# A graph-attention kernel: order of VectorE's value weighing, score sums and first scans inside a batch of edges

**Trace summary.** One profiled execution on the slowest core, in us unless ns is written; L12 is line 12 of the kernel. 1 busy time (PEld: TensorE's weight loads), 2 busy tenths in 40 slices (PEclk: granted clock), 3 DMA queues, 4 the chain that ended last, 5 costly groups with the idle time before them and its releaser, 6 DMA issues.

```text
span 5433.0 us, 111542 instructions
## 1 busy us (share of the span) xinstructions
PE 4577.1 (84%) x21799; PEld 3445.1 (63%) x21800; DVE 4163.7 (77%) x9780; ACT 2529.9 (47%) x6983; POOL 2860.4 (53%) x3099
## 2 busy tenths in 40 slices
PE   5989999999979899999998889999999973149980
PEld 3457777777744677777777447777777752136750
DVE  4569999999978799999998878999999988500018
ACT  0146666666610566666665016666666643212210
POOL 2157777777601677777775127777777731220004
PEclk9989999999999899999999999999999985569995
DMA  4468888888733788888886448888888853322114
GB/s 154 148 218 249 249 251 248 252 252 248 232 119 135 242 246 252 253 245 255 251 248 191 141 146 248 255 252 250 253 250 253 252 169 104 117 65 95 63 58 133
DMA packets 579713, 1092.53 MB, mean 201 GB/s; under 512 B 116077, under 2 KB 377629, under 8 KB 579632
## 3 DMA queue, kind: packets, MB, share of 16 engines
q0 software_dynamic: 246976, 814.13, 47.7%
q1 hardware_dynamic: 325456, 271.02, 16.9%
q10 hardware_dynamic: 7200, 6.56, 0.3%
HBM read 969.02 MB, written 122.43 MB: 201 GB/s over the span
## 4 chain that ended last, share of the span: by engine, by line
PE 32%; DVE 32%; issue 22%; POOL 6%; DMA 5%; DVEq 3%; ACT 1%; SPq 0%; POOLq 0%; ACTq 0%
DVE s_W L1505 9%; PE psA L1140 8%; PE psQ L1084 7%; PE psQ L1056 5%; POOL s_ring L878 5%; PE psQ L609 4%; DMA s_ring<-kv_dram,s_idxb 3%; PE psA L623 2%; PE psT L623 2%; DVE s_prod L1425 2%; DVE s_prod L1431 1%; DVE psA L1518 1%; DVE s_M L1482 1%; PE psA L1127 1%; DVE s_F L1480 1%
## 5 line engine op out<-in xcount | busy, mean ns | idle before, releaser
L878 POOL DMA_INDIRECT s_ring<-kv_dram,s_idxb x2640 | 2552.7, 967 | 982.7 <-issue 752.2
L1140 PE MATMUL psA<-s_W,s_G 128*128 128x272 f32 x5280 | 1488.8, 407 | 101.0 <-DVE psA L1518 95.3
L1084 PE MATMUL psQ<-s_qring,s_OH 128*128 128x264 f32 x5280 | 1460.1, 402 | 47.8 <-DVE s_prod L1431 26.0
L1084 PEld LDWEIGHTS psQ<-s_qring,s_OH 128*128 128x128 f32 x5280 | 944.9, 193 | 200.8 <-issue 57.9
L1140 PEld LDWEIGHTS psA<-s_W,s_G 128*128 128x128 f32 x5280 | 903.4, 191 | 244.3 <-issue 140.1
L1425 DVE TENSOR_TENSOR s_prod<-psQ,s_ring 128x1024 f32<-128x1024 f32 x660 | 802.7, 1216 | 266.5 <-PE psQ L1084 127.9
L1505 DVE TENSOR_TENSOR s_W<-s_ring,s_PP 128x256 f32<-128x256 f32 x2640 | 945.1, 420 | 32.1 <-PE psA L1140 10.2
L925 ACT ACTIVATE s_G<-s_iota_r,s_ndl 128x128 f32<-128x128 f32 x2640 | 880.0, 391 | 10.8 <-PE psA L1064 10.7
L1440 DVE TENSOR_REDUCE s_alpha<-s_prod 128x32 f32<-128x1056 f32 x660 | 826.9, 1253 | 27.8 <-DVE s_prod L1431 0.7
L978 ACT ACTIVATE s_acc<-psA x1320 | 518.2, 393 | 568.7 <-PE psA L1127 544.7
L940 ACT ACTIVATE s_OH<-psG 128x512 f32<-128x512 f32 x660 | 394.1, 597 | 611.8 <-PE psG L1073 600.5
(11 more groups left out here) (234 smaller groups left out, 4422.1 us busy)
## 6 DMA issues: line engine op xcount, KB each, us to landing
s_qring<-qx_dram SPq DMA_DIRECT2D x1320, 132.0 KB
s_ring<-kv_dram,s_idxb POOLq DMA_INDIRECT x2640, 3.8
qx_dram<-s_ring POOLq DMA_DIRECT2D x75, 521.0 KB, 4.4
kv_dram<-s_ring POOLq DMA_DIRECT2D x75, 512.0 KB, 3.2
s_G<-qx_dram SPq DMA_DIRECT2D x75, 257.0 KB, 2.8
s_res<-res_dram SPq DMA_DIRECT2D x165, 64.5 KB
slots_dram<-s_prod POOLq DMA_DIRECT2D x16, 512.0 KB, 9.6
s_ring<-in_w SPq DMA_DIRECT2D x16, 512.0 KB, 4.7
```

The source lines that it names most:

```text
L878: pool.indirect_dma_start(kv[:, an.r, t, :], None, kv_dram, bass.IndirectOffsetOnAxis(ap=idxb[:, an.r, t:t + 1], axis=0)).then_inc(kv_in[a ...
L1084: last = pe.matmul(psQ[:, j, 0:QW], OH[:, j, :], qring[:, 2 * x.i + h, :], start=True, stop=True)
L1140: last = pe.matmul(here, G[:, q.r, q.i * J + j, :], W[:, q.half, j, :, :].rearrange("p h w -> p (h w)"), start=False, stop=True, skip_grou ...
```

**Timings so far.**

| what | value |
|---|---|
| time, median of 3 runs | 5448.13 us (5444.53 to 5448.14) |
| time of the profiled execution | 5436.4 us, of which the span 5433.0 us |
| TensorE matmul busy | 4577.1 us (84% of the span) |
| VectorE busy | 4163.7 us (77%) |
| GpSimd busy | 2860.4 us (53%) |
| ScalarE busy | 2529.9 us (47%) |
| mean granted TensorE clock | 0.937 of full speed |
| chain that ended last | PE 32%, DVE 32%, issue 22%, POOL 6%, DMA 5% |

**Reference program.**

```python
def transformer_conv(x, src, dst, edge_attr, p, heads, d):
    q = (x @ p['Wq'] + p['bq']).reshape(n, heads, d)
    k = ...; v = ...; e = (edge_attr @ p['We']).reshape(-1, heads, d)
    kj = k[src] + e
    vj = v[src] + e
    alpha = jnp.einsum('ehd,ehd->eh', q[dst], kj) / jnp.sqrt(d)
    m = jax.ops.segment_max(alpha, dst, num_segments=n)
    ex = jnp.exp(alpha - m[dst])
    denom = jax.ops.segment_sum(ex, dst, num_segments=n)
    w = ex / (denom[dst] + EPS)
    out = jax.ops.segment_sum(w[:, :, None] * vj, dst, num_segments=n)
    ...
    return beta * xr + (1.0 - beta) * out

h = transformer_conv(layernorm(x), ..., p1)
h = transformer_conv(h, ..., p2)
h = transformer_conv(h, ..., p2)
x = x + h
x = x + mixture_of_experts(layernorm(x))
```

**Modification.** VectorE runs the same instructions in another order, and no other engine's program changes. In groups 0, 2 and 3 of a batch `weigh` comes ahead of `reduce_scores`; in group 1 it stays behind `maxima_4`. `maxima_1` of a batch moves from the end of that batch's group 3 to group 0 of the next batch, between `edge_term` and `weigh`.

```diff
                         edge_term(quad(i))
+                        if i == 0:
+                            maxima_1(batch(-1))
+                        if i != 1:
+                            weigh(quad(i - LQ))
                         reduce_scores(quad(i))
                         if i == 1:
                             maxima_4(batch(-1))
-                        weigh(quad(i - LQ))
-                        if i == 1:
+                            weigh(quad(i - LQ))
                             rescale(batch(-1))
-                        if i == QB - 1:
-                            maxima_1(batch(0))
```

**After the run.** Run time went up by 2.7%.

The changed kernel takes 5594.26 us (median, 5593.57 to 5595.86) where the kernel before takes 5446.33 us (5442.73 to 5448.14): a ratio of 1.0273, 95% interval 1.0255 to 1.0291. It is slower by 148 us, 0.90 us in each of 165 batches. The forecast was 5630 us, between 5550 and 5690.

The account below looks back on a forecast made before the run. The prediction took one chain alternating between VectorE and TensorE, about 21.1 us a batch, as the bound; its terms, 0.85 and 0.25 us, sum to 1.1 us in 165 batches, about 180 us, giving 5630 us, range 5550 to 5690.

Parts of the forecast that it names:

- First term: End of group 3: the later sum of scores stalls TensorE's transpose 0.85 us a batch, holding back the next scores.
- Second term: Group 0: first scans (0.95 us) delay the maxima's second part, scores start about 0.5 us sooner; net 0.25 us a batch.
- the rest of the reordering: Everything in the batch beyond the two terms: the prediction took no other stage to be touched and added nothing.
- The prediction's way to a faster kernel: VectorE's idle 0.61 and 0.22 us ahead of scores are recovered: half a microsecond saved a batch, about 5365 us; chance of faster 0.04.
- the moved scans are the whole cost: Rival set up for the experiments: the first scans' move causes all the loss; putting them back gives about 5446 us.
- each swap costs a third: Rival set up for the experiments: weighing first costs a third of the loss in each of groups 0, 2 and 3.

**Why the prediction was right, and by how much its terms were off.**

**What decided the time.** The change moved work on a chain that passes between VectorE and TensorE once in each batch of 16 tiles. The main cause of the slowdown of 148 us is that the sum of the scores of the batch's last group now stands behind a weighing of 1.34 us, while TensorE needs that sum for a transpose between the two halves of the next query expansion. TensorE stood still there for 0.54 us a batch, and the expansion's second half, the next scores and all that follows came later. Two runs show it: with the sum put ahead of the weighing again in the last group alone, the kernel took 5462.29 instead of 5594.26 us; with VectorE's order left as changed and only TensorE's transpose moved behind the expansion's second half, it took 5460.18 us. Either way some 133 us go, 0.80 us a batch. The moved scans are the other cause: 39 us by themselves, and more beside a late sum, as told below.

**First term, the stall at the transpose: predicted 0.85 us a batch, measured about 0.80 us.** The prediction let the sum end 1.34 us later, took 0.1 us off for a gap that the weighing fills and added 0.1 us for the signal to TensorE. The sum ended 1.16 us later (3.87 instead of 2.71 us after the start of the scores of its group), and the transpose started 0.06 us behind its end, so the gap was wider and the signal shorter than said; both make the stall shorter. Against the kernel with the sum first, the trace shows 0.71 us as a longer way from the rescaling to the transpose, and 0.13 us behind it: with the sum first, transpose to next scores takes 1.51 us, with the weighing first 1.64 us. The transpose that started after a pause took 0.33 instead of 0.27 us, and the second half of the expansion started 0.44 us after it instead of 0.25 us.

**Second term, the scans ahead of the second part of the maxima: predicted 0.25 us, measured 0.24 us.** With the weighing first in the first and third group only, the kernel took 5423.50 us; with the scans moved as well, 5462.29 us, which is 38.8 us or 0.24 us in each of 165 batches. The traces of these two kernels have both sides of it: scores to the maxima's way down took 0.89 us more (5.30 against 4.41 us; 0.95 us was said), and transpose to scores 0.62 us less (1.51 against 2.13 us; 0.5 us was said), as the scores no longer queue behind the scans. The prediction lowered its net 0.45 us to 0.25 us because less is lost where the loop turns. The traces agree: a batch behind which the loop does not turn got 0.34 us longer, one behind which it turns 0.07 us (means over 81 batches each).

**The step that failed: the rest of the reordering was priced at nothing.** The sum 0.85 + 0.25 = 1.1 us a batch (5630 us) left out what the weighing gives in the other groups. There the part of the change without the last group's swap and without the moved scans makes the kernel faster: 5423.50 against 5441.65 us, 0.11 us a batch. The gap ahead of the sum was seen in the last group and taken off there; the same gap in the first group, on the chain as well, was overlooked. With it the parts are -0.11 + 0.24 + 0.80 = 0.93 us a batch. That they add up is no proof, as they are steps from one kernel to the next, from 5441.65 to 5594.26 us. Against the kernel before of its own series the changed kernel lost 148 us and not 153; this kernel before took 4.7 us more in that series than in the one of the experiments, and a difference between 5594.26 us and a kernel of the experiments is known no better than that.

**The terms are not independent, which the prediction did not say.** With the scans left at the end of the batch and the weighing first in all three groups, the kernel took 5505.46 us, so the late sum costs 82 us there (against 5423.50 us), not 132 us. The scans then run while TensorE does the second half of the expansion, so that part of the delay falls into time in which VectorE was busy anyway: transpose to next scores took 1.82 us instead of 2.13 us. Moved into the next group, the scans leave VectorE nothing to do in that gap: it sat idle for 1.67 us ahead of the scores. By the same times the scans cost 39 us with the sum on time (5462.29 against 5423.50 us) and 89 us with it late (5594.26 against 5505.46 us). So 0.80 and 0.24 us are the prices in one order only; in the other they are 0.50 and 0.54 us. The prediction's first term let the whole stall pass on to the next scores, which holds only because the scans have left that gap. Added up without this link, the two terms came as close as they did partly by luck.

**The rivals.** The prediction's way to a faster kernel, in which VectorE's idle time ahead of the scores is recovered, did not happen: that idle time grew from 266.5 to 484.3 us over the whole kernel. Of it, 400.6 us were ended by TensorE, which was now waiting itself. That the moved scans are the whole cost, and that each swap costs a third, were both refuted: putting the scans back left the kernel at 5505.46 us, and two of the three swaps by themselves made the kernel 18 us faster.

A word on how such a gap is found: the Trainium skill, in "Perfetto Trace Analysis", section "Optimization Strategy", says to look for the gaps on the engine that matters and for the semaphore that each waits on. This case's trace agrees: one new line in TensorE's waits (22.2 us in 41 times from 400 to 1300 us) names both the transpose and the sum that held it. The busy shares would not have told: TensorE's is 83% after and 84% before.

**What to carry to other kernels.**

Before two instructions of one engine are swapped, ask of each which other engine waits for its result and how long it can be late: here the sum had 0.47 us to spare in one group and was delayed by 1.16 us, while the same swap in two other groups gained 18 us. A wait in the middle of an engine's program also holds back what stands behind it and doesn't need the awaited value; moving the waiting instruction behind the independent work (the transpose behind the second half of the expansion) took back 134 us without touching the late producer, though a part of that may be the transpose's own place. And work that moves off the end of a stage may leave a gap there instead of shortening it.

**What the runs showed of the hardware.**

In these traces an instruction of VectorE that needs nothing of the one before starts ahead of that one's end: the weighing started 0.10 us after the start of an edge term that is shown with 0.20 us. The sum, which waits for a semaphore of the edge term, started 0.24 us after it in one group and 0.32 us in another. The Trainium skill, "VectorE: DVE Perf Modes", section "The DRAIN you can't avoid", says that a next instruction that is not held starts earlier. The trace agrees: the weighing starts 0.10 us before the edge term's shown end. The section's remark on a chain of copies, "the semaphore costs nothing extra here", does not carry over to an instruction that waits on its own engine's semaphore: between the two orders the stretch from scores to the maxima differs by 0.15 us (3.74 against 3.89 us), and here the measurement decides.

A pause of half a microsecond on TensorE also cost a little beyond itself: the second half of the expansion started 0.44 instead of 0.25 us after the transpose, and the next scores 0.13 us later (1.64 against 1.51 us). The granted clock was 1.00, the level of 2.4 GHz, from 400 to 1300 us before and after, so it was not the clock. That the matmuls behind the pause lose their overlap with those before would fit, but was not isolated.
